# Two transformer layers: the last experts and the final normalization in one block, with the normalization shared between two engines

## The edit

`experts1_routed` and `combine1` become one block, so the last stage's loads are released by the counters of the adds (`k.s_added`) and not by the end of a block. SyncE issues the loads of three groups of the first sum, waits for the second sum's adds, loads the second sum's group 0, and goes on with the two sums in turns. GpSimd makes a shift per group (minus mean times reciprocal deviation); ScalarE normalizes groups 0 to 6 with it, VectorE the last. The second sum is loaded into the space that held early expert weights (`k.freed`). All eight blocks are opened with `no_gpsimd_drain=True`, and `setup` counts its GpSimd operations and waits for them.

```diff
 def setup(k):
...
-    with k.nc.Block() as block:
+    with k.nc.Block(no_gpsimd_drain=True) as block:
         @block.gpsimd
         def _(pool):
             pool.memset(k.ident[:, :], 0.0).then_inc(s_ident0, 1)
-            pool.memset(k.neg_half[:, :], -0.5)
-            pool.wait_ge(s_ident0, 1)
+            pool.memset(k.neg_half[:, :], -0.5).then_inc(s_ident0, 1)
+            pool.wait_ge(s_ident0, 2)
             pool.affine_select(out=k.ident[:, :], in_=k.ident[:, :], compare_op=ALU.not_equal, fill=1.0,
-                               base=0, pattern=[[-1, P]], channel_multiplier=1)
+                               base=0, pattern=[[-1, P]], channel_multiplier=1).then_inc(s_ident0, 1)
+            pool.wait_ge(s_ident0, 3)
...
-    freed = rt("early", [P, NC * 2 * KD * CH])
+    freed = k.freed = rt("early", [P, NC * 2 * KD * CH])
...
-def experts1_routed(k):
+def experts1_routed(k, block, ctx):
...
-        s_y = [sem(f"results_added{a}") for a in range(2)]
+    s_y = k.s_added = [sem(f"results_added{a}") for a in range(2)]
...
-                for a in range(2):
-                    pool.wait_ge(s_y[a], 16 * E1 // 2)
...
-def combine1(k):
+def combine1(k, block, ctx):
...
-        other = k.sb("c1_other", [P, NT, D], F32, ctx)
+    other = k.freed[:, 0:NT * D].rearrange("p (i d) -> p i d", d=D)
+    shift = k.sb("c1_shift", [P, NT], F32, ctx)
...
-            def _(sp):
-                for c in range(NG):
-                    sp.dma_start(k.x[:, c * NL:(c + 1) * NL, :], tiles(k.sums[0][0:T, :])[c]).then_inc(s_a[c], 16)
-                    sp.dma_start(other[:, c * NL:(c + 1) * NL, :], tiles(k.sums[1][0:T, :])[c]).then_inc(s_b[c], 16)
-                for c in range(NG):
-                    sp.wait_ge(s_ln, NL * (c + 1))
-                    sp.dma_start(tiles(io["out"])[c], k.x[:, c * NL:(c + 1) * NL, :]).then_inc(s_st, 16)
-                sp.wait_ge(s_st, 16 * NG)
...
+    def _(sp):
+        sp.wait_ge(k.s_added[0], 8 * E1)
+        for g in range(NG + 3):
+            if g < NG:
+                sp.dma_start(k.x[:, g * NL:(g + 1) * NL, :], tiles(k.sums[0][0:T, :])[g]).then_inc(s_a[g], 16)
+            if g == 2:
+                sp.wait_ge(k.s_added[1], 8 * E1)
+            if g == 2 or g >= 4:
+                c = g - 2 if g == 2 else g - 3
+                sp.dma_start(other[:, c * NL:(c + 1) * NL, :], tiles(k.sums[1][0:T, :])[c]).then_inc(s_b[c], 16)
+        for c in range(NG):
+            if c < NG - 1:
+                sp.wait_ge(s_ln, NL * (c + 1))
+            else:
+                sp.wait_ge(s_last, NL)
+            sp.dma_start(tiles(io["out"])[c], k.x[:, c * NL:(c + 1) * NL, :]).then_inc(s_st, 16)
+        sp.wait_ge(s_st, 16 * NG)
...
+    def _(pool):
+        for c in range(NG):
+            t = slice(c * NL, (c + 1) * NL)
+            pool.wait_ge(s_stat, 2 * NL * (c + 1))
+            ln_rstd(k, pool, c * NL, NL, s_var, s_rstd, c)
+            if c < NG - 1:
+                pool.wait_ge(s_rstd, c + 1)
+                pool.tensor_tensor(shift[:, t], k.mv[:, t, 0], k.rstd[:, t], ALU.mult).then_inc(s_shift, 1)
+                pool.wait_ge(s_shift, 2 * c + 1)
+                pool.tensor_scalar(shift[:, t], shift[:, t], -1.0, 0.0, ALU.mult, ALU.add).then_inc(s_shift, 1)
+
+    @block.scalar
+    def _(act):
+        for c in range(NG - 1):
+            act.wait_ge(s_shift, 2 * c + 2)
+            for i in range(c * NL, c * NL + NL):
+                act.activation(k.x[:, i, :], k.x[:, i, :], ACT.Identity, bias=shift[:, i:i + 1],
+                               scale=k.rstd[:, i:i + 1]).then_inc(s_ln, 1)
+
+    @block.vector
+    def _(vec):
+        for c in range(NG):
...
+            vec.tensor_tensor(k.x[:, t, :], k.x[:, t, :], other[:, t, :], ALU.add).then_inc(s_sum, 1)
+            vec.wait_ge(s_sum, c + 1)
+            for i in range(c * NL, c * NL + NL):
+                ln_stats(k, vec, i, s_stat, i)
+        vec.wait_ge(s_rstd, NG)
+        for i in range(NT - NL, NT):
+            ln_apply(k, vec, i).then_inc(s_last, 1)
...
-            experts1_routed(k)
-            combine1(k)
+            with ExitStack() as ctx, nc.Block(no_gpsimd_drain=True) as block:
+                experts1_routed(k, block, ctx)
+                combine1(k, block, ctx)
```

More of the change, by code:

```diff
@@ L195, in attention0 @@
         number = {what: n for n, what in enumerate(turned)}
-        with nc.Block() as block:
+        with nc.Block(no_gpsimd_drain=True) as block:
             @block.sync
@@ L2829, in combine1 @@
-def combine1(k):
+    U, NX, NR = 12, 4, 6
+    two = lambda name, shape, dt=F32: [k.sb(f"e1_{name}{p}", shape, dt, ctx) for p in range(2)] * (U // 2)
+    four = lambda name, shape, dt=F32: [k.sb(f"e1_{name}{p}", shape, dt, ctx) for p in range(NX)] * (U // NX)
+    w1_raw = k.w1_early + [k.sb(f"e1_w1_raw{p}", [P, KD, 2 * F1], F32, ctx)[:, :, :] for p in range(10, U)]
+    w1_hi, w1_lo = two("w1_hi", [P, KD, 2 * F1], F32R), two("w1_lo", [P, KD, 2 * F1], F32R)
+    pairs = lambda name, n, dt=F32: [a for a in [k.sb(f"e1_{name}{q}", [P, 3, D], dt, ctx) for q in range(n)] for _ in range(2)] * (U // 2 // n)
@@ new lines, in experts1_routed @@
+    w2_hi, w2_lo = pairs("w2_hi", 2, F32R), pairs("w2_lo", 2, F32R)
+    w2_raw = [a for a in k.w2_early + [k.w2_third] for _ in range(2)]
+    mine = lambda p: slice(2 * (p % 2), 2 + p % 2)
+    xg = (k.xg_early + [k.sb(f"e1_xg{p}", [CAP, D + E1], F32, ctx)[:, :] for p in range(3, NR)]) * (U // NR)
+    xt_hi, xt_lo = two("xt_hi", [P, KD * CAP], F32R), two("xt_lo", [P, KD * CAP], F32R)
+    weight = four("weight", [CAP, 1])
+    si, hf = two("si", [CAP, F1]), two("hf", [CAP, 2 * P])
+    own = lambda p: slice(p % 2 * (2 * P - F1), p % 2 * (2 * P - F1) + F1)
@@ new lines, in experts1_routed @@
+    other = lambda p: slice(F1, 2 * P) if p % 2 == 0 else slice(0, 2 * P - F1)
+    ht_hi, ht_lo = two("ht_hi", [P, 2 * CAP], F32R), two("ht_lo", [P, 2 * CAP], F32R)
+    y = four("y", [CAP, D])
+    sem = lambda n: k.sem("e1_" + n)
+    s_w = k.s_w1_early + [sem(f"gate_up_loaded{p}") for p in range(10, U)]
+    s_v = [a for a in k.s_w2_early + [sem("down_loaded5")] for _ in range(2)]
+    s_g = (k.s_xg_early + [sem(f"rows_gathered{p}") for p in range(3, NR)]) * (U // NR)
+    s_zero, s_wt = sem("hidden_zeroed"), sem("weights_kept")
@@ new lines, in experts1_routed @@
+    gathered = lambda h, p: 16 * (U // NR * h + p // NR + 1)
+    s_y = k.s_added = [sem(f"results_added{a}") for a in range(2)]
+    s_whi, s_wlo, s_vhi, s_vlo = sem("gate_up_hi"), sem("gate_up_lo"), sem("down_hi"), sem("down_lo")
+    s_tps, s_thi, s_tlo = sem("turned"), sem("turned_hi"), sem("turned_lo")
+    s_gu, s_si, s_h = sem("gate_up"), sem("silu"), sem("hidden")
+    s_ht, s_hh, s_hlo = sem("hidden_turned"), sem("hidden_hi"), sem("hidden_lo")
+    s_dn, s_ysb = sem("down"), sem("results")
@@ new lines, in experts1_routed, with load @@
+    nothing = lambda h, p: None
+    past = lambda h, p, n: not (isinstance(h, int) and U * h + p < n)
+    added = lambda h, p: 16 * (U // 2 * h + p // 2)
+    @block.sync
+    def _(sp):
+        def load(h, p):
+            if not past(h, p, 10):
+                return
+            e = U * h + p
+            if past(h, p, U):
+                sp.wait_ge(s_wlo, e - U + 1)
+            sp.dma_start(w1_raw[p][:, :, :].rearrange("p b n -> p (b n)"),
+                         io["w_gate_up"][bass.ds(e, 1)].rearrange("e p n -> p (e n)")).then_inc(s_w[p], 16)
+            if p % 2 == 0:
+                if past(h, p, U):
+                    sp.wait_ge(s_vlo, e - U + 2)
+                sp.dma_start(w2_raw[p][:, :, :].rearrange("p f n -> p (f n)"),
+                             io["w_down"][bass.ds(U // 2 * h + p // 2, 1)].rearrange("q p n -> p (q n)")).then_inc(s_v[p], 16)
+        three_stages(sp, E1, nothing, nothing, nothing, ahead=load, unroll=U, lead=10)
@@ new lines, in _, with gather, add_results @@
+    @block.gpsimd
+    def _(pool):
+        for p in range(2):
+            pool.memset(hf[p][:, other(p)], 0.0).then_inc(s_zero, 1)
+        def gather(h, p):
+            e = U * h + p
+            if e >= NR:
+                pool.wait_ge(s_g[p], gathered(h, p) - 16)
+                pool.wait_ge(s_wt, e - NR + 1)
+            pool.indirect_dma_start(xg[p][:, :], None, k.rows1, bass.IndirectOffsetOnAxis(k.token_of[:, e:e + 1], 0)
+                                    ).then_inc(s_g[p], 16)
+        def add_results(h, p):
+            e = U * h + p
+            a = p % 2
+            if past(h, p, 2):
+                pool.wait_ge(s_y[a], added(h, p))
+            pool.wait_ge(s_ysb, e + 1)
+            pool.indirect_dma_start(k.sums[a], bass.IndirectOffsetOnAxis(k.target_of[:, e:e + 1], 0), y[p][:, :], None,
+                                    compute_op=ALU.add).then_inc(s_y[a], 16)
+        for g in range(-2, E1 + 1):
+            if g + 5 < E1:
+                gather((g + 5) // U, (g + 5) % U)
+            if g == 1:
+                for c in range(NC):
```

(164 more changed lines are left out.)

179 lines of the change are left out of this document (removed).

## What the kernel has to compute

```python
# x: 2048 x 512
buf = rows of x gathered for each expert                    # 64 x 96 x 512
h   = silu(buf @ w_gate) * (buf @ w_up)                     # 64 x 96 x 192
out = h @ w_down                                            # 64 x 96 x 512
y   = sum over a token's experts of weight * out            # segment_sum
x   = layernorm(x + y + shared_expert(x))                   # no scale, no bias
```

## Baseline

| | us |
|---|---|
| time, median of 3 runs (1537.88 to 1548.5) | 1543.93 |
| the profiled execution, its time | 1536.24 |
| the profiled execution, its span | 1534.5 |
| TensorE busy | 1323.9 (86%) |
| VectorE busy | 1079.5 (70%) |
| GpSimd busy | 744.8 (49%) |
| ScalarE busy | 737.6 (48%) |
| the last add into a sum is issued by GpSimd | 1484.12 |
| the first load of the last stage is issued | 1495.19 |
| VectorE's first sum in the last stage | 1500.44 |

### Its profile

One profiled execution on the slowest core, in us unless ns is written; L12 is line 12 of the kernel. 1 busy time (PEld: TensorE's weight loads), 2 busy tenths in 40 slices (PEclk: granted clock), 3 DMA queues, 4 the chain that ended last, 5 costly groups with the idle time before them and its releaser, 6 DMA issues. The chain is left out here.

```text
span 1534.5 us, 21395 instructions
## 1 busy us (share of the span) xinstructions
PE 1323.9 (86%) x7221; PEld 1103.4 (72%) x7221; DVE 1079.5 (70%) x1816; ACT 737.6 (48%) x1175; POOL 744.8 (49%) x654
## 2 busy tenths in 40 slices
PE   5999859999899999936999789998798899999950
PEld 4787647787677777726999679988567677777740
DVE  5678748433588888865885556676396788888847
ACT  4121124110388888822555354444234788888840
POOL 1455530001388887633664323333164576777734
PEclk9899979999899999977999899999998999999985
DMA  4000031003256666632110000002357999999938
GB/s 172 1 1 28 28 111 33 1 0 139 85 170 219 189 224 204 235 123 58 56 42 2 14 25 1 1 1 104 112 210 258 304 337 338 340 339 338 323 53 328
DMA packets 81896, 212.87 MB, mean 139 GB/s; under 512 B 20433, under 2 KB 23505, under 8 KB 79377
## 3 DMA queue, kind: packets, MB, share of 16 engines
q1 hardware_dynamic: 50160, 133.30, 24.0%
q0 software_dynamic: 31120, 77.38, 18.0%
q10 hardware_dynamic: 528, 1.05, 0.2%
HBM read 208.91 MB, written 46.79 MB: 167 GB/s over the span
## 5 line engine op out<-in xcount | busy, mean ns | idle before, releaser
L66 PE MATMUL bank<-e_w_hi,e_xt_hi 128*96 128x384 f32 (+1 forms) x444 | 168.8, 380 | 3.4 <-DVE e_w_lo L2803 3.4
L68 PE MATMUL bank<-e_w_hi,e_xt_lo 128*96 128x384 f32 (+1 forms) x444 | 161.4, 364 | 0.0
L67 PE MATMUL bank<-e_w_lo,e_xt_hi 128*96 128x384 f32 (+1 forms) x444 | 161.1, 363 | 0.0
L2692 POOL DMA_INDIRECT sums<-e_y,r_target_of x64 | 105.9, 1654 | 71.5 <-DMA sums<-e_y,r_target_of 36.7
L1240 DVE TENSOR_TENSOR e_w_lo<-e_w_raw,e_w_hi 128x2048 fp32r<-128x2048 f32 x47 | 107.8, 2293 | 32.9 <-ACT e_w_hi L1197 32.9
L1092 POOL DMA_INDIRECT e_xg<-rows,r_token_of x47 | 90.4, 1924 | 43.5 <-PE bank L68 24.4
L231 POOL TENSOR_TENSOR a_read<-a_read_n 128x256 f32<-128x256 f32 x64 | 50.3, 785 | 104.8 <-DVE a_read_n L452 104.8
L1823 POOL TENSOR_TENSOR q_g_lo<-q_gf,a_g 128x512 fp32r<-128x512 f32 x32 | 41.6, 1301 | 111.1 <-ACT a_g L1985 111.1
L66 PE MATMUL bank<-e_w_hi,e_ht_hi 128*96 128x512 f32 (+1 forms) x222 | 87.7, 395 | 2.4 <-DVE e_ht_lo L2815 1.2
L1197 ACT ACTIVATE e_w_hi<-e_w_raw 128x2048 fp32r<-128x2048 f32 x47 | 89.7, 1909 | 0.0
L67 PE MATMUL bank<-e_w_lo,e_ht_hi 128*96 128x512 f32 (+1 forms) x222 | 87.4, 394 | 0.0
(11 more groups left out here) (489 smaller groups left out, 4511.6 us busy)
## 6 DMA issues: line engine op xcount, KB each, us to landing
r_early<-in_w_gate_up SPq DMA_DIRECT2D x38, 768.0 KB, 17.0
r_early<-in_w_down SPq DMA_DIRECT2D x17, 768.0 KB, 12.4
results<-e_y SPq DMA_DIRECT2D x47, 256.0 KB, 3.6
rows<-resid SPq DMA_DIRECT2D x8, 1024.0 KB, 4.5
resid<-in_w_down SPq DMA_DIRECT2D x10, 768.0 KB, 14.1
resid<-in_w_gate_up SPq DMA_DIRECT2D x10, 768.0 KB, 18.0
e_w_raw<-in_w_gate_up SPq DMA_DIRECT2D x10, 768.0 KB, 18.8
r_w_first<-in_w_gate_up SPq DMA_DIRECT2D x6, 768.0 KB
```

The costliest lines, as they stand in the source:

```text
L66: pe.matmul(out, a_hi, b_hi, start=start, stop=False)
L67: pe.matmul(out, a_hi, b_lo, start=False, stop=False)
L68: return pe.matmul(out, a_lo, b_hi, start=False, stop=stop)
L2692: pool.indirect_dma_start(k.sums[p % 2], bass.IndirectOffsetOnAxis(k.target_of[:, e:e + 1], 0), y[p][:, :], None, compute_op=ALU.add).then ...
```

## Measured

Change in run time: -0.76%.

| | before | after |
|---|---|---|
| time, median of 9 runs each (us) | 1540.27 (1536.93 to 1548.5) | 1528.44 (1522.83 to 1534.7) |
| ratio of after to before | | 0.9924, 95% interval 0.9899 to 0.995 |
| the profiled execution: time, span | 1536.24, 1534.5 | 1522.83, 1521.1 |
| the last add is issued at | 1484.12 | 1479.71 |
| from there: the second sum's first load is issued | +11.5 | +5.8 |

The kernel became faster by 11.8 us in the medians, 7.7 to 15.6 us by the interval of the ratio. The two profiles differ by 13.4 us. The chain of waits, as the profile follows it, ends with VectorE's last applies and its own drain and not with the last store; that store shows in SyncE's wait for it at the end, 2.4 us before and 2.9 after.

The account below looks back on a forecast made before the run. In the last 50 us, GpSimd's drain holds the loads, then the vector engine bounds the stage. Two terms, together about 14 us, less 1 and 2 to 3 us, net about 10: 1544 to 1534 us, between 1527 and 1541.

Parts of the forecast that it names:

- The first term: Start of the last stage: loads wait for the adds' counters, so the first group is complete about 7 us sooner, near 1493.5.
- the first sum's three groups earlier still: Loads of the last stage: they start at about 1488.5, and the first sum's three groups start even before that.
- the order's cost only at the second pair: Last stage's loads: the second pair waits for three more 0.5 MB transfers, 4 us against 2.9 of vector work; 1 us lost.
- The second term: Last stage: seven of eight groups normalized on the idle scalar engine; of 7.8 us of applies about 6.8 leave the vector engine.
- GpSimd's pace: Last stage: with two more small shift operations per group, a GpSimd chain of about 3.3 us may set the pace; 2 to 3 us lost.
- the way to a slower kernel: GpSimd, last stage: each new operation takes 1.7 us, a group 5.6, time about 1552 us; chance of over 1% slower 0.04.
- The drains of the other blocks, counted as zero: Ends of the other blocks: taking out GpSimd's drains gains zero, as they are hidden behind other engines.

## Looking back

### Why the prediction was right, and where it was not

**The main cause.** The kernel got faster because its tail, from the issue of the last add to the end, shrank from 50.4 to 41.4 us. Two parts make it up. GpSimd's drain, with which the kernel before ends each block, had held the loads of the last stage at the end of the routed experts for 6.5 us after the last add had landed: the kernel before, with no change but its drains left out, has a tail of 44.2 us. And VectorE set the pace of the last stage: with the changed kernel's normalizing operations (the applies) put back on VectorE the tail is 45.7 us instead of 41.4, so the applies on ScalarE matter as well. Step by step: 50.4 us before, 44.2 without drains (6.2 gained), 39.2 with the applies on ScalarE, one block and the loads of the two sums in pairs (5.0 more), and 41.4 with the head start of the first sum's loads, which gives 2.2 back (1.1 by a second profile of the same last stage, 40.3). Putting the two stages into one block is not itself needed for the first part: without drains, separate blocks start their loads as early (4.6 us after the last add's issue).

These parts are read in the traces. By time alone the drains' share is not clear of the noise: the kernel before took 0.9977 of its time (0.9949 to 1.0004) without the drain at the routed experts' end, and 0.9984 (0.9962 to 1.0006) without any.

**The time.** 1534 us was predicted, from a gain of 10 us on 1544; measured were 1528.4 us against 1540.3 in the same sessions, a gain of 11.8 us with 7.7 to 15.6 by the interval. Of the 5.6 us between 1534 and 1528.4, 3.7 are the base: 1544 was the median of three runs, 1540.3 is that of nine. The tail alone gained 9.0 us: 5.0 up to the first sum and 4.6 from there to the last apply, less 0.6 because the last store ends 3.8 us after the last apply instead of 3.2. That this is close to the 10 us forecast is in part luck, as two errors cancel: the earlier loads brought 2 us less than counted, and GpSimd cost 0.5 us where 2 to 3 had been taken off.

**The first term, about 7 us from the earlier loads,** had the right cause and was too large: the first group's sum begins 5.0 us sooner (11.3 instead of 16.3 us after the last add's issue). The step that failed is "the first sum's three groups earlier still", counted as a help. The early loads run beside the last add, whose landing took 5.8 us here, 4.6 and 4.8 in two other profiles with them, and 4.1 to 4.3 in five without; and when the second sum's first load is issued, only part of the 1.5 MB has moved. The stretches of the changed kernel (us, busy us per engine, granted clock, DMA share, GB/s) show how much:

```profile
1479.70:1485.50 5.80, 0.00 (x0) 0.00 (x0) 0.00 (x0) 0.00 (x0) 1.40 (x1) 0.54 0.71 155
1485.50:1491.00 5.50, 0.00 (x0) 0.00 (x0) 0.00 (x0) 0.00 (x0) 0.00 (x0) 0.50 1.04 394
```

That is 0.9 MB, the adds included, up to the release, and 2.2 MB from there until the first pair is complete, a pair being 1.0 MB: the rest of the head start and further groups travel with the load that VectorE waits for. With all loads after both counters, in pairs, the first sum begins 9.6 us after the last add's issue instead of 11.3, that is 6.7 us sooner than before, nearly the 7 of the term, and the tail is 39.2 us. The prediction had priced the order's cost only at the second pair, 1 us; there it was 1.2 us (a sum every 2.86 us, but 4.04 between the first two).

**The second term, 6.8 us off VectorE,** held: from the first sum to the end of the last apply VectorE needed 30.9 us before and 26.3 after. 0.90 us per group for seven groups are 6.3; the second pair's delay takes 1.2 of them, and 0.5 go because VectorE now waits 1.1 us for GpSimd's reciprocal root of the last group instead of 0.6.

**GpSimd's pace, 2 to 3 us lost to a chain of 3.3 us per group,** did not come about, and the way to a slower kernel, with 1.7 us for every new operation, even less. One group of the changed kernel on GpSimd, in order of time, and VectorE's sum beside it:

```profile
1498.14 1.12 POOL L101 TENSOR_SCALAR var<-mv 128x2 f32<-128x2 f32 x1 [1.49 <-DVE mv L96]
1499.35 0.70 POOL L103 TENSOR_TENSOR rstd<-var,neg_half 128x2 f32<-128x2 f32 x1
1500.13 0.20 POOL L2868 TENSOR_TENSOR c_shift<-mv,rstd 128x2 f32<-128x2 f32 x1
1500.41 0.19 POOL L2870 TENSOR_SCALAR c_shift<-c_shift 128x2 f32<-128x2 f32 x1
```

```profile
1497.97 1.21 DVE L2886 TENSOR_TENSOR resid<-resid,r_early 128x1024 f32<-128x1024 f32 x1
```

The chain takes 2.46 us, less than VectorE's 2.86. Only the one operation that meets VectorE's sum is stretched, to that sum's end (1.12 us against 0.24 where no sum runs); the three after it, beside the statistics, take 0.70, 0.20 and 0.19 us. The term was mis-sized in both halves. The old pair takes 1.8 us here instead of 2.2, and the new pair 0.4 where the 3.3 left it 1.1. The mistake was to take the mean of the power (the reciprocal square root), 1.7 us, for its own length. In the kernel before the power took 1.98 us in the six groups where it met VectorE's sum and 0.72 and 0.85 in the two where it did not; one meeting and the sum beside it, before:

```profile
1506.86 1.98 POOL L102 TENSOR_TENSOR rstd<-var,neg_half 128x2 f32<-128x2 f32 x1
```

```profile
1507.07 1.22 DVE L2863 TENSOR_TENSOR resid<-resid,c_other 128x1024 f32<-128x1024 f32 x1
```

The Trainium skill, "SBUF — State Buffer", section "Who interferes with whom", says that a VectorE instruction with two SBUF inputs contends with a GpSimd instruction that reads SBUF, that the shared ports are an exclusive lock, and that the order of issue decides who waits. By that rule a group pays for one meeting, not for four; the trace agrees, with 1.12 us for the operation that meets the sum. On the order it does not agree everywhere: in the lines from the kernel before the power begins 0.2 us ahead of the sum, and yet it is the power that is stretched, while the sum takes 1.22 us as elsewhere.

**The drains of the other blocks, counted as zero,** were so as far as the runs can tell. In the kernel before GpSimd was through with its drain 2.0 to 17.3 us before the block ended in all five blocks between the setup, whose drain took 0.4 us, and the routed experts. With only these drains left out, the kernel before took 1.0011 times as long (0.9981 to 1.0041), which allows a gain of at most 2.9 us. The two profiles differ by 3.8 us at the end of layer 1's routing (1191.7 before, 1187.9 after), which looked like a gain: the other two changed kernels without these drains were there at 1187.5 and 1187.6, and with the drains put back into the changed kernel it was 1192.9. But with the same drains left out of the kernel before it was 1189.8, and with all its drains out 1195.7. What goes with the earlier ends is the mean granted clock of TensorE between 200 and 400 us, as a share of full speed: 0.91 in the three profiles with all of these drains, 0.94 to 0.96 in four of the five without, and 0.92 in the fifth, the one with all drains out of the kernel before. So leaving the drains out is not enough for the higher clock; whether it has a part in it stays open.

**What stays open.** Between the 9.0 us of the tail and the 11.8 us of the medians lie 2.8 us that no run explains; the interval of the ratio holds 9.0 as well. The tail of each kernel is read from one profile; the same last stage in a second kernel gave 51.0 us beside the 50.4, and 40.3 beside the 41.4.

### What to carry to other kernels

Where a stage only needs the landing of some transfers, let it wait for their counters and not for the end of a block that drains GpSimd; look in the trace whether a drain starts after the last counter is in, and leave it out to the end, or, as in the run with one drain left out, it comes back in the next block. What the drain had covered needs counters of its own, as in the setup here. A head start for loads has to be checked in the trace: here the early loads were not through when the load that is waited for was issued, they shared the DMA with it, and the add that everything waited on landed 0.4 to 1.7 us later beside them. An operation that is long because it meets another engine's shows its own length where nothing meets it; use that one when more operations are to be added.

### What the runs showed of the hardware

A drain of GpSimd took 4.5 to 8.0 us in the kernel before at the end of the four blocks in which GpSimd had issued indirect DMAs, and 0.4 to 1.1 us at the end of the four in which it had issued none. The one at the routed experts' end, 6.5 us, began after the last add's counter was in. Left out once, it took 7.4 us one block later, 34 us after the last add had landed. So the landing of those transfers is not what it waits for; what it does wait for is not shown.

The loop over the 64 experts ran at one of two paces, whatever the change at its end: from the end of the routing to the last add's issue it took 292 us in five profiles (the kernel before, its three variants, the kernel after) and 300 us in the three variants of the kernel after. In the slower one with all loads behind both counters TensorE waits for gathered rows between 1290 and 1430 us (who waited for whom: us in total, times, longest), and in the kernel after no such wait is listed:

```profile
PEld bank L2712 <- DMA e_xg<-rows,r_token_of: 13.4, 15, 1.3
...
PEld bank L2712 <- DMA r_low<-rows,r_token_of: 5.0, 7, 1.6
```

The two other slower profiles show the same waits: over the loop (1200 to 1470 us) the load queue waited 24 to 25 us for gathered rows in the three slower profiles and at most 1.4 us in the five faster ones. Whether these waits are the cause of the slower pace or come with it is not shown. All three have the common block, as has the kernel after, which ran at the faster pace; whether the block makes the slower pace more frequent was not tried. Eight us would cover most of the spread of the times (12 us in either kernel), but the pace is known for the profiled runs alone.

In the tail the loads from device memory alone moved 384 to 391 GB/s (1487 to 1491 us). The Trainium skill, "DMA: Bandwidth & Descriptors", section "Where 436 GB/s comes from", has the memory side bind at about 358 GB/s for such transfers and the ports' side at 435; with the one core running, the trace lies above the first and under the second.
